# Transposing 8-bit softmax probabilities by DMA in place of TensorE in a one-core attention and LUT-FFN kernel

## Chip, cores and metric

One core of one Trainium2 chip. The metric is device time in microseconds (us), lower is better. "Exp" below is the softmax exponential of one unit, "cast" the widening of its transposed 8-bit values to bf16.

## What is computed

Four sequences of 256 tokens with 256 channels go through a gated cross attention with quantised operands, then through a gated feed-forward net whose weights are looked up in a table of 16 values. Batches are flattened, so all 1024 tokens attend to all 1024 context tokens, in 16 heads of 16 channels.

```python
q = (layernorm(x) @ Wq + bq).reshape(1, B*N, H, hd)          # 1024 tokens, H = 16, hd = 16
k, v = split((ctx @ Wkv + bkv).reshape(1, -1, 2, H, hd))     # 1024 keys
q = fq_sym(q * scale, axis=-1); k = fq_sym(k, axis=-1); v = fq_sym(v, axis=2)
attn = softmax(einsum('bhqd,bhkd->bhqk', q, k), axis=-1)
attn = fq_unsigned(attn, axis=-1)                            # rounded to 0..255 of the row's maximum
out = einsum('bhqk,bhkd->bhqd', attn, v) @ Wp + bp
x = x + tanh(g_xattn[0]) * out
gate, up, down = lut[gate_idx], lut[up_idx], lut[down_idx]   # 688 x 256 and 256 x 688
y = layernorm(x)
x = x + tanh(g_ffn[0]) * ((silu(y @ gate.T) * (y @ up.T)) @ down.T)
```

## The kernel before

Tokens lie on partitions in 8 tiles of 128 (`NT`). A **unit** u = 16 t + h is one head h of one tile t: 128 tokens by 1024 keys, 128 units in all. The engines run programs written out by hand, in order, and meet only in semaphores. One unit goes through these steps:

1. `scores(u)` (L946, TensorE): two matmuls of 512 keys into the PSUM tile `S[u % 2]`, two of which exist, so scores of u + 2 wait for the exp of u (L939).
2. `max_unit(u)` (L699, VectorE): the row extreme of `S` with `accum_out`, into `ebias`. The trace names its output `vTint`.
3. `exp_unit(u)` (L422, ScalarE): exp of 1024 scores, written as 8-bit integers 0 to 255 into `p8[u % 2]`, with the row sum.
4. `transpose_p(u)` (L960, TensorE): groups of four neighbouring 8-bit values are seen as one fp32, so two 128x128 fp32 transposes into the PSUM bank `PT` transpose the unit.
5. `store_pT(u)` (L431, ScalarE; for h = 9 of tiles from 2 on `copy_pT`, L706, VectorE): copy of `PT` to `p8T[u % 4]` in SBUF.
6. The cast (L339, GpSimd): 1024 uint8 values per partition to bf16 in `probsT[u % 4]`.
7. `times_v(u)` (L973, TensorE): eight matmuls of 16 columns into the PSUM bank `O`; TensorE gives it `LAG` = 3 units after the unit's own place (the loop at L1070 to L1083).

Per tile there is work beside the units, at hand-set heads (L187 to L204): at h = `ON` VectorE normalises `O` of the tile before (`onorm`), at `OT` TensorE transposes it into the other half of `PT` within `transpose_p`, at `PROJ` it is projected, at `X1` added to x; `NORM` spreads the second layernorm's 15 small VectorE steps over heads 7 to 14 and at `YT` its result `yn` is transposed. Gate and up matmuls (`GU`, L1032), `TANH`, `SILU` and `DOWN` (L1044) belong to the tile two before. The queries of the next tile are made at `QP` to `QODD`, partly by GpSimd (`quantise_q`).

Weights are decoded during the first 29 units: piece i of 30 is made at unit i - 1. VectorE marks places (`hot`, L669) in an index tile `spread[m % 2]`, TensorE picks (L992, up to 60 small matmuls), ScalarE stores (L446, before the next exp). The index tiles come by the queue of SyncE (SP), in order for matrices m = 0, 1, 2: the 16-bit indices go to DRAM (L240), SP waits until they have landed (`kept`, L242), and eight DMAs of 344 KB bring them back broadcast (L247); for m = 2 SP first waits until the nine pieces of matrix 0 are marked (L245). After that SP issues only the eight stores of the result (L251).

After the last unit come the rest of tile 6 and all of tile 7's feed-forward (from L1085).

## Time and profile before

| | |
|---|---|
| median of 3 runs | 379.8 us (378.74 to 381.66) |
| span of the profiled execution | 381.7 us |
| TensorE matmul busy | 312.3 us (82%) |
| VectorE busy | 293.4 us (77%) |
| ScalarE busy | 253.9 us (67%) |
| GpSimd busy | 181.2 us (47%) |
| mean granted TensorE clock | 0.870 of full speed |

The profiled execution's own time is its span and the little that lies around it; it stands at the upper end of the three runs, 1.9 us above their median. The units run from 52 us (first exp) to 358 us (last). Busy is time in which an engine works on data; a wait counts as idle. The views quoted below are the busy time of each engine by stretches, the chain of waits (what released each step of the work that ended last, followed back), the costliest groups of instructions, the timeline, and what each line waited for.

### The profile page before, as it was taken

The numbers are of one execution on the slowest core, as the hardware profiler recorded it, in microseconds if no ns is written. First come the engines' busy times: TensorE is split into PE (matmuls) and PEld (weight loads), VectorE is DVE, ScalarE is ACT, GpSimd is POOL, SyncE is SP. The second block draws the span as 40 slices with busy tenths as digits, with TensorE's granted clock in tenths as the row PEclk, the third lists the DMA queues.
The fourth block names the chain that finished last, engine by engine and source line by source line (L and its number), as shares of the span: only waits on it lengthen the run. The fifth ranks groups of instructions, "written<-read, shape, count | busy, mean of one in ns | idle before, by whom it ended". The sixth has DMA issues, their size and how long they took to land.

```text
span 381.7 us, 10230 instructions
## 1 busy us (share of the span) xinstructions
PE 312.3 (82%) x4008; PEld 246.6 (65%) x4008; DVE 293.4 (77%) x633; ACT 253.9 (67%) x494; POOL 181.2 (47%) x210
## 2 busy tenths in 40 slices
PE   7766574679099999988979979878897998888887
PEld 7446453567088788766756757666675675666776
DVE  0899492559256799769998998998999899889563
ACT  1186332336145677689879979988987997998611
POOL 5121123239213338345845765674584576555400
PEclk9998758555555799559999999999999999999999
DMA  7799889729910000000000000000000000000000
GB/s 239 233 195 114 117 159 131 114 42 118 126 20 3 3 3 4 2 2 0 3 3 14 2 2 15 3 2 14 2 3 1 15 2 0 16 2 2 15 15 14
DMA packets 6767, 16.87 MB, mean 44 GB/s; under 512 B 1600, under 2 KB 5056, under 8 KB 6336
## 3 DMA queue, kind: packets, MB, share of 16 engines
q1 hardware_dynamic: 4768, 14.78, 23.2%
q10 hardware_dynamic: 1952, 1.44, 1.3%
q8 instruction: 32, 0.52, 0.6%
q14 instruction: 15, 0.12, 0.1%
HBM read 14.11 MB, written 2.11 MB: 42 GB/s over the span
## 4 chain that ended last, share of the span: by engine, by line
PE 49%; issue 16%; DVE 13%; DMA 11%; ACT 7%; SPq 1%; POOL 1%; ACTq 0%; DVEq 0%; POOLq 0%
PE S L946 12%; PE W L992 8%; DMA idx_dram<-idx 8%; PE W L1032 8%; PE PT L960 7%; DVE vTint L699 5%; PE O L973 4%; PE W L1044 4%; ACT p L422 4%; DMA idx_sb<-idx 3%; DVE hot L669 2%; PE W L889 2%; PE S L1032 2%; PE W L1013 2%; DVE yn L748 2%
## 5 line engine op out<-in xcount | busy, mean ns | idle before, releaser
L339 POOL TENSOR_SCALAR probsT<-p8T 128x1024 bf16<-128x1024 uint8 x128 | 133.7, 1046 | 138.6 <-ACT p8T L431 133.0
L699 DVE TENSOR_SCALAR_CACHE_REDUCE vTint<-S 128x1024 bf16<-128x1024 f32 x128 | 155.5, 1219 | 17.4 <-PE S L946 16.3
L422 ACT ACTIVATE p<-S,ebias 128x1024 uint8<-128x1024 f32 x128 | 143.2, 1119 | 26.2 <-DVE vTint L699 25.4
L946 PE MATMUL S<-keysT,queriesT 128*128 128x512 f16 x256 | 86.5, 423 | 12.5 <-ACT p L422 6.7
L431 ACT COPY p8T<-PT 128x512 uint16<-128x512 uint16 x122 | 71.3, 584 | 3.7 <-PE PT L964 2.8
L960 PEld LDWEIGHTS PT<-ident,p 128*128 128x128 f32 x256 | 35.8, 155 | 52.4 <-issue 29.3
L973 PEld LDWEIGHTS O<-vint,probsT 128*128 128x128 bf16 x1024 | 54.8, 118 | 18.3 <-issue 10.3
L960 PE MATMUL PT<-ident,p 128*128 128x128 f32 x256 | 55.9, 304 | 10.6 <-DVE yn L748 7.5
L669 DVE TENSOR_SCALAR hot<-spread,group_sb 128x1280 bf16<-128x1280 bf16 (+3 forms) x60 | 34.5, 615 | 38.7 <-PE W L992 33.4
L973 PE MATMUL O<-vint,probsT 128*128 128x16 bf16 x1024 | 53.1, 178 | 11.7 <-issue 9.6
L992 PE MATMUL W<-pickers,hot 128*128 128x16 bf16 (+1 forms) x1608 | 48.2, 173 | 12.2 <-issue 11.4
L992 PEld LDWEIGHTS W<-pickers,hot 128*128 128x128 bf16 (+1 forms) x1608 | 46.5, 103 | 14.4 <-issue 13.8
L1044 PE MATMUL W<-wd,hT 128*128 128x256 f32 x96 | 24.9, 387 | 6.2 <-DVE queriesT L633 5.6
L946 PEld LDWEIGHTS S<-keysT,queriesT 128*128 128x128 f16 x256 | 18.2, 99 | 16.6 <-ACT p L422 9.6
L1032 PE MATMUL W<-yT,wg 128*128 128x128 f32 x160 | 27.1, 292 | 0.5 <-ACT yT L459 0.5
L422 ACT ACTIVATION_READ_ACCUMULATOR p<-S,ebias 128x1 f32 x128 | 25.6, 200 | 0.0
L1032 PE MATMUL W<-yT,wu 128*128 128x128 f32 x160 | 24.5, 276 | 0.0
L1044 PEld LDWEIGHTS W<-wd,hT 128*128 128x128 f32 x96 | 16.6, 190 | 8.5 <-DVE queriesT L633 6.1
L1032 PEld LDWEIGHTS W<-yT,wg 128*128 128x128 f32 x160 | 21.6, 196 | 0.7 <-ACT yT L459 0.7
L1032 PEld LDWEIGHTS W<-yT,wu 128*128 128x128 f32 x160 | 21.3, 194 | 0.0
L446 ACT COPY wg<-W 128x160 f32<-128x160 f32 (+1 forms) x9 | 2.6, 286 | 22.0 <-PE W L992 21.7
L446 ACT COPY wu<-W 128x160 f32<-128x160 f32 (+1 forms) x9 | 2.6, 286 | 20.7 <-PE W L992 20.7
(130 smaller groups left out, 355.4 us busy)
## 6 DMA issues: line engine op xcount, KB each, us to landing
spread<-idx_dram SPq DMA_DIRECT2D x24, 344.0 KB, 14.0
idx_sb<-idx SPq DMA_DIRECT2D x3, 688.0 KB, 12.6
idx_dram<-idx SPq DMA_DIRECT2D x3, 344.0 KB, 22.7
ctxT_sb<-ctxT SPq DMA_DIRECT2D x2, 512.0 KB, 8.1
x_sb<-x SPq DMA_DIRECT2D x1, 1024.0 KB, 9.6
out<-x SPq DMA_DIRECT2D x8, 128.0 KB, 1.7
wkv_sb<-Wkv ACTq DMA_DIRECT2D x2, 256.0 KB, 6.9
wq_sb<-Wq ACTq DMA_DIRECT2D x1, 256.0 KB, 10.5
```

The costliest lines, as they stand in the source:

```text
L339: pool.tensor_scalar(probsT[u % NB][:, :, :, :].rearrange("p a b c -> p (a b c)"), p8T[u % NB][:, :].bitcast(u8), 1.0, 0.0, ALU.mult, ALU. ...
L422: nc.scalar.activation(p8[u % 2][:, :], S[u % 2][:, :], ACT.Exp, bias=ebias[u % 2][:, :], scale=-1.0, accum_out=psum_of_exp[t % 2][:, h:h ...
L431: nc.scalar.copy(p8T[u % NB][:, :].bitcast(u16), PT[:, 0:BLK * P].bitcast(u16)).then_inc(s["pT_stored"], 1)
L669: last = nc.vector.tensor_scalar(target, source, group_sb[:, v:v + 1], None, ALU.is_equal)
L699: nc.vector.tensor_scalar(unused[:, u % 2, :], S[u % 2][:, :], math.log(PMAX), None, ALU.add, ALU.min, accum_out=ebias[u % 2][:, :]).then_ ...
L748: nc.vector.tensor_scalar(yn[:, :], x1[p % 2][:, :], mv2[:, 0:1], rs[1][:, :], ALU.subtract, ALU.mult).then_inc(s["yn_ready"], 1)
L946: last = nc.tensor.matmul(S[u % 2][:, c * HALF:(c + 1) * HALF], queriesT[t % 2][:, h, :], keysT[:, h // 2, c * HALF:(c + 1) * HALF], start ...
L960: last = nc.tensor.transpose(PT[:, b * P:(b + 1) * P], p8[u % 2][:, b * P * PACK:(b + 1) * P * PACK].bitcast(fp32), ident[:, :])
L973: last = nc.tensor.matmul(O[:, h * D:(h + 1) * D], probsT[u % NB][:, i // PACK, :, i % PACK], vint[:, i, h * D:(h + 1) * D], start=(i == 0 ...
L992: last = nc.tensor.matmul(W[0][0:rows, col:col + IR], hot[i % HOTS][v][:, first:first + rows], pickers[:, v, e, :], start=(v == e == 0), s ...
L1032: last = nc.tensor.matmul(group_bank(p, g)[:, half + j * P:half + (j + 1) * P], w[:, k, c * P:(c + 1) * P], yT[:, k, :], start=(k == 0), s ...
L1044: last = nc.tensor.matmul(W[1][:, 0:C], hT[:, c * P:(c + 1) * P], wd[:, c, :], start=(c == 0), stop=(c == FCH - 1))
```

## The change

- `transpose_p`, `store_pT` and `copy_pT` go. SP issues instead, for each unit, one DMA transpose from `p8[u % 4]`, seen as 512 two-byte pairs, to `p8T[u % 4]`, four blocks of 128x128. `PACK` becomes 2: the key order in `probsT` and in `vint` follows it.
- `p8` gets four buffers instead of two; exp of u waits for the landing of the transpose of u - 4. Each `p8T` buffer has its own landing semaphore; the cast waits for it.
- SP's program: after matrix 2's indices are kept, the loop over units begins; the broadcast of matrix 2 is issued in it behind the transpose of unit 8, and the store of tile t - 3 behind that of unit 16 t + 1.
- `times_v` runs 4 units behind instead of 3. `ON`, `OT`, `PROJ`, `X1` move one head later, `QBIAS` one earlier, `NORM` is pressed into heads 8 to 14. The transposes of `onorm` and `yn` become instructions of their own, with the semaphore `rowsT_ready`.

```diff
-    PACK = 4
+    PACK = 2
+    NP8 = 4
-    LAG = 3
+    LAG = 4
-        p8 = [sb(f"p8_{i}", [P, KEYS], u8) for i in range(2)]
-        p8T = [sb(f"p8T{i}", [P, BLK * P], u32) for i in range(NB)]
+        p8 = [sb(f"p8_{i}", [P, KEYS], u8) for i in range(NP8)]
+        p8T = [sb(f"p8T{i}", [P, BLK, P], u16) for i in range(NB)]
...
-        QP, QBIAS, QMAX_AT, QSCALE, QINV = 1, 4, 4, 6, 7
+        QP, QBIAS, QMAX_AT, QSCALE, QINV = 1, 3, 4, 6, 7
-        ON, OT, PROJ, X1, YT = 3, 4, 5, 6, 14
-        NORM = ((7, 0), (8, 0), (8, 0), (9, 0), (9, 1), ...
+        ON, OT, PROJ, X1, YT = 4, 5, 6, 7, 14
+        NORM = ((8, 0), (8, 0), (8, 1), (9, 0), (9, 1), ...
-        DVE_COPIES = (9,)
+        STORE = 1
+        SPREAD_LAST = 8
@@ sync
                 sp.wait_ge(kept[m], 16)
-                if m >= 2:
-                    sp.wait_ge(s["hot_ready"], len([q for q in PIECES if q[0] <= m - 2]))
-                for v in range(VG):
-                    sp.dma_start(spread[m % 2][v * IR:(v + 1) * IR, :], idx_dram[m, :, :]).then_inc(in_spread[m], 16)
+                if m < 2:
+                    spread_indices(m)
...
+            for u in range(NT * H):
+                sp.wait_ge(s["probs_ready"], u + 1)
+                if u >= NB:
+                    sp.wait_ge(s["probsT_ready"], u - NB + 1)
+                sp.dma_start_transpose(p8T[u % NB][:, :, :], p8[u % NP8][:, :].bitcast(u16)).then_inc(p8T_landed[u % NB], 16)
+                if u == SPREAD_LAST:
+                    sp.wait_ge(s["hot_ready"], len([q for q in PIECES if q[0] == 0]))
+                    spread_indices(2)
+                t, h = divmod(u, H)
+                if t >= 3 and h == STORE:
+                    store(t - 3)
@@ gpsimd
-                pool.wait_ge(s["pT_stored"], u + 1)
+                pool.wait_ge(p8T_landed[u % NB], 16 * (u // NB + 1))
@@ scalar, exp_unit
-                if u >= 2:
-                    act.wait_ge(s["pT_ready"], u - 1)
+                if u >= NP8:
+                    act.wait_ge(p8T_landed[(u - NP8) % NB], 16 * ((u - NP8) // NB + 1))
-            def store_pT(u):
-                if u >= 2 * H and u % H in DVE_COPIES:
-                    return
-                act.wait_ge(s["pT_ready"], u + 1)
-                if u >= NB:
-                    act.wait_ge(s["probsT_ready"], u - NB + 1)
-                nc.scalar.copy(p8T[u % NB][:, :].bitcast(u16), PT[:, 0:BLK * P].bitcast(u16)).then_inc(s["pT_stored"], 1)
@@ tensor
-            def transpose_p(u, rows=None):
-                pe.wait_ge(s["probs_ready"], u + 1)
-                if u:
-                    pe.wait_ge(s["pT_stored"], u)
...
-                for b in range(BLK):
-                    last = nc.tensor.transpose(PT[:, b * P:(b + 1) * P],
-                                               p8[u % 2][:, b * P * PACK:(b + 1) * P * PACK].bitcast(fp32), ident[:, :])
+            def transpose_o(p):
+                pe.wait_ge(s["onorm_ready"], p + 1)
...
+            def transpose_y(p):
+                pe.wait_ge(s["yn_ready"], p + 1)
+                pe.wait_ge(s["oT_stored"], 2 * (p + 1))
...
             gate_up(last_tile - 1, 0)
-            transpose_p(NT * H - 1)
+            times_v(NT * H - 4)
+            gate_up(last_tile - 1, 1)
             times_v(NT * H - 3)
-            gate_up(last_tile - 1, 1)
+            gate_up(last_tile - 1, 2)
             times_v(NT * H - 2)
-            gate_up(last_tile - 1, 2)
+            gate_up(last_tile - 1, 3)
             times_v(NT * H - 1)
```

## Rows read from the trace of the kernel before

**Rows 1.** windows: length; busy PE, PEld, DVE, ACT, POOL; clock; DMA share, GB/s

```profile
124.40:166.50 42.10, 40.32 (x814) 32.50 (x812) 36.32 (x77) 29.16 (x64) 18.90 (x22) 0.78 0.01 3
242.65:274.61 31.96, 27.87 (x273) 21.33 (x274) 28.88 (x64) 28.07 (x55) 20.28 (x24) 1.00 0.02 6
```

**Rows 2.** chain of waits, one step in two tiles: start, duration, what

```profile
242.65 0.96 PE W L1013 x4
...
274.61 0.86 PE W L1013 x4
```

**Rows 3.** groups, 242.65 to 274.61 us: operation | busy us, mean ns | idle

```profile
L699 DVE TENSOR_SCALAR_CACHE_REDUCE vTint<-S 128x1024 bf16<-128x1024 f32 x17 | 20.7, 1220 | 2.1 <-PE S L946 2.1
...
L339 POOL TENSOR_SCALAR probsT<-p8T 128x1024 bf16<-128x1024 uint8 x17 | 17.7, 1045 | 12.7 <-ACT p8T L431 12.1 <-PE O L973 0.5
...
L431 ACT COPY p8T<-PT 128x512 uint16<-128x512 uint16 x15 | 8.8, 586 | 0.3 <-PE PT L964 0.3
...
L960 PE MATMUL PT<-ident,p 128*128 128x128 f32 x32 | 6.3, 280 | 1.5 <-DVE yn L748 1.1 <-ACT p8T L431 0.4
...
L706 DVE COPY p8T<-PT 128x256 uint32<-128x256 uint32 x1 | 0.4, 424 | 0.5 <-PE PT L960 0.5
```

**Rows 4.** timeline of SP's queue: start us, duration, what it issues

```profile
51.19 3.56 SPq L247 DMA_DIRECT2D spread<-idx_dram  x8
54.79 0.43 SPq L240 DMA_DIRECT2D idx_dram<-idx  x1
84.07 4.21 SPq L247 DMA_DIRECT2D spread<-idx_dram  x8
```

**Rows 5.** lines L240, L247 and L251 one after another, from issue to landing

```profile
DMA to landing us min/median/max: 5.3/22.7/24.9
DMA to landing us min/median/max: 5.1/14.0/22.4
DMA to landing us min/median/max: 1.7/1.7/2.8
```

**Rows 6.** timeline of ScalarE: exps of units 5, 8, 14, 16: start, duration

```profile
79.92 1.12 ACT L422 ACTIVATE p<-S,ebias 128x1024 uint8<-128x1024 f32 x1
...
88.93 1.11 ACT L422 ACTIVATE p<-S,ebias 128x1024 uint8<-128x1024 f32 x1 [0.19 <-DVE vTint L699]
...
118.19 1.12 ACT L422 ACTIVATE p<-S,ebias 128x1024 uint8<-128x1024 f32 x1
...
124.45 1.12 ACT L422 ACTIVATE p<-S,ebias 128x1024 uint8<-128x1024 f32 x1
```

**Rows 7.** timeline of TensorE, one unit of the decoding stage

```profile
116.21 1.75 PE L992 MATMUL W<-pickers,hot 128*128 128x16 bf16 x60
117.81 1.01 PE L946 MATMUL S<-keysT,queriesT 128*128 128x512 f16 x2
118.62 0.64 PE L960 MATMUL PT<-ident,p 128*128 128x128 f32 x2
119.05 0.44 PE L973 MATMUL O<-vint,probsT 128*128 128x16 bf16 x8
```

**Rows 8.** waits from 50 to 130 us: waiting line <- releaser: us, times, longest

```profile
PE W L992 <- issue: 11.4, 2, 8.5
...
PE O L973 <- issue: 9.6, 1, 9.6
```

**Rows 9.** windows as in the first group, around the end of matrix 2's broadcast

```profile
104.00:108.00 4.00, 2.32 (x69) 2.05 (x70) 0.28 (x1) 0.28 (x2) 0.00 (x0) 0.50 0.72 87
108.00:112.00 4.00, 4.00 (x82) 3.46 (x81) 2.84 (x6) 1.87 (x6) 1.04 (x1) 0.50 0.02 2
```

**Rows 10.** timeline of TensorE, a pair of scores matmuls in a later tile

```profile
268.12 0.59 PE L946 MATMUL S<-keysT,queriesT 128*128 128x512 f16 x2
```

**Rows 11.** timeline, last exp's end on ScalarE and VectorE's last onorm

```profile
358.22 0.20 ACT L422 ACTIVATION_READ_ACCUMULATOR p<-S,ebias 128x1 f32 x1
...
362.26 0.42 DVE L717 TENSOR_TENSOR onorm<-O,rsum 128x256 f32<-128x256 f32 x1 [3.55 <-PE O L973]
```

85 lines of the change are left out of this document (29 added, 56 removed).

## The prediction

> **What bounds the kernel now.** I read the busy time by windows first. The span falls into a front (to 52 us), a stage with decoding of weights (to about 155 us), the later tiles, and a tail behind the last exp. In the later tiles one tile repeats exactly: the chain of waits has the same step 31.96 us apart [rows 2], so 16 units take 1.99 us each. In that window VectorE is busy 28.88 us, ScalarE 28.07, TensorE 27.87, GpSimd 20.28 [rows 1]: three engines at 87 to 90%, so taking work from one of them gives only what the next one leaves. The groups of that window tell what VectorE still waits for: 2.1 us ahead of the maxima, for scores of TensorE, and 0.5 us ahead of its one copy of `PT` [rows 3]. These waits stand in the light units (heads 15, 0, 1, 2), where the round scores, maximum, exp, scores of u + 2 sets the pace with two `S` tiles, and where ScalarE's copy and TensorE's transposes lie in that round. In units 16 to 31 TensorE is the fullest, 40.32 of 42.10 us, at a granted clock of 0.78 [rows 1]. Around 115 us, at the 1.2 GHz level, its unit is decode, scores, transposes, product with v, without a gap [rows 7], and exps 14 and 16 are 6.26 us apart [rows 6], 3.13 us per unit. DMA matters in this stage only: the waits show TensorE standing 11.4 us and 9.6 us for "issue" [rows 8], no semaphore, while broadcasts are in flight.
>
> **The change, step by step.**
>
> *The later tiles.* Taken away per tile: 32 transposes of TensorE, 6.3 us, with 1.5 us of idle before them; 15 copies of ScalarE, 8.8 us; one copy of VectorE, 0.42 us and 0.5 us of wait [rows 3]. Added: 16 DMA transposes on SP and the 16 engines, which sit at a share of 0.02 there [rows 1]. TensorE falls to about 27.87 - 6.3 = 21.6 us and ScalarE to 19.3 us. VectorE stays at 28.88 - 0.42 = 28.46 us and is the bound. Its idle was 31.96 - 28.88 = 3.08 us. I take the 0.5 away with the copy, let the 2.1 for scores halve to 1.0, since the round in the light units is shorter without the copy ahead of an exp, but still has scores, maximum and exp in it, and leave about 0.5 of small waits and 0.2 for the denser `NORM`. A tile is then 28.46 + 1.0 + 0.7 = 30.2 us, 1.7 less (at most 3.5 less, if all idle goes; at least nothing). From 178.9 us to the last exp at 357.2 are 178.3 / 31.9 = 5.6 tiles: **-9.5 us** (0 to -19.6).
>
> *The DMA transpose: pace and delay.* No row shows one. Two figures matter, the pace T at which they follow one another and the delay L from exp to landing. The nearest rows are a store of 128 KB, as many bytes, which lands 1.7 us after its issue (L251's row), and the second broadcast to be issued as eight DMAs of 344 KB, in flight from 84.07 us [rows 4] to about 107.5 us, where the DMA share falls to 0.02 [rows 9]: 2752 KB in 23.4 us, or 1.1 us for 128 KB. Bound below: T = 0.4 us (an issue of L240 or L247 on SP takes 0.43 to 0.53 us [rows 4]), L = 1.7. Bound above: the four blocks of 128x128 go as four such stores, one after another, 6.8 us each way. A transpose breaks 128 rows of 1 KB into smaller pieces, so I stand a little above the near ends: T = 1.3, L = 1.7 + 1.3 = 3.0 us. T is then hidden under 1.89 us per unit. L is hidden too: the product with v of u stands behind scores of u + 5, which wait for exp of u + 3, three units or some 5.5 us after exp of u; landing 3.0 and cast 1.05 [rows 3] make 4.05. Even in order around the round exp of u, landing, cast, product (0.4), scores (0.6), maximum (1.2), exp (1.1), which reaches unit u + 6, L would have to be over 6.6 us to take more than 6 times 1.89 us. The stores and the wait for `probsT_ready` of four units back cost SP nothing there, as both are long fulfilled.
>
> The Trainium skill has two figures that disagree. In "VectorE: DVE Perf Modes", section "The three transpose paths", a DMA transpose of one 128x128 two-byte block is given 1309 ns against 390 ns on TensorE. Four blocks one after another would by that be 5.2 us per unit, an estimate from that page, and the change a heavy loss. "DMA: Bandwidth & Descriptors", section "Latency and other measured facts", gives a DMA transpose 261 GB/s, which would be 0.5 us for 128 KB. No run here shows either yet.
>
> *Units 0 to 5.* What is moved is SP's wait for matrix 2's indices. It issues them at 54.79 us [rows 4], and they take 22.7 us to land (third landing of L240; the others are 5.3 and 24.9 [rows 5]) behind the broadcast of 51.19 us: 77.5 us. Before, nobody waited for that. Now SP's whole loop stands behind it, so the transpose of unit 0, whose exp is long done, starts at 77.5. Late next are exp of unit 4 (it waits for landing 0) and the product of unit 0, ahead of the decode in unit 4 on TensorE. Landing 0 at 80.5, cast to 81.6, product to 82.1, a decode of 1.6 (start of L992 to start of L946 [rows 7]), then exp 5 at 83.9 instead of 79.92 [rows 6]: **+4.0 us** (L = 1.7: +2.7; L = 6.8: +7.8).
>
> *Decoding units.* Each loses the transposes, 119.05 - 118.62 = 0.43 us of TensorE's 3.13 [rows 7]. Units 6 to 8 give 3 x 0.43 = 1.3 back, so exp 8 is at 91.6, +2.7 against 88.93 [rows 6].
>
> *Matrix 2's broadcast.* SP now issues it behind the transpose of unit 8, at 93.0 instead of 84.07. With its 23.4 us it is in flight until 116.4 us, and transposes 9 to 12 are queued behind it. TensorE can do units 9 to 12 (11 us, and its stand of 9.6 us for "issue" [rows 8] fits in) and then stands at the product of unit 9: landing 117.4, cast 118.5, product 118.9, decode 120.5, exp 14 at 120.7 against 118.19: +2.5; two units later +1.6 against 124.45 [rows 6]. The marks of matrix 2 are wanted only from unit 16 on, so they are in time.
>
> *Units 16 to 31 and the first six of tile 2.* TensorE loses 16 x 0.43 = 6.9 of 40.32 us, so VectorE's 36.32 us [rows 1] become the bound; with the idle of the later tiles added that is some 39 of 42.10 us: **-3 us**; then 1 us more up to 178.9.
>
> *Tail.* From the end of the last exp, 358.4 us, to VectorE's `onorm` at 362.26 [rows 11] are 3.9 us, with transposes, copy, cast and product in it; gate and up matmuls fill TensorE. By DMA it is 3.0 + 1.05 + 0.4 + 0.4 of handing over = 4.9: **+1.0 us**.
>
> *Sum* against the profiled span of 381.7 us: +1.6 - 3.0 - 1.0 - 9.5 + 1.0 = -10.9, so 370.8 us. The median of the runs is 1.9 us below that execution: **369 us**.
>
> **The rivals.**
>
> *A: DMA sets the pace (slower).* Place: SP and the DMA ring. If T is over 1.99 us, every later unit takes T. At 2.4 us, 96 units from 166.5 us take 230 instead of 191 us, +39, 419 us; at 6.8 us all 128 units run from 77.5 us on at that pace, some 960 us. For it: 128 more DMAs, one per unit, on one queue, and small pieces. Against it: 1.1 us for as many bytes at the broadcast's rate, and idle engines. Chance 0.20.
>
> *B: VectorE's idle stays.* If the waits for scores come from the round of the two `S` tiles alone, only copy and its wait go, 0.9 us per tile, -5 us, and the early stage gives back some: about 377 us. For it: the round is 0.6 + 1.2 + 1.1 with handovers, 3.2 us per two units, hardly changed. Against it: exps in light units start right behind a copy. Chance 0.12, most of it within 1%.
>
> *C: the early stage loses more.* Transposes, broadcasts and the stands for "issue" share the DMA rings; if one more stand of 9.6 us [rows 8] falls outside the time in which TensorE waits anyway, 379 us. Chance 0.10.
>
> *D: TensorE's clock.* It is granted 1.00 in the later tiles at 27.87 us busy, and 0.78 in units 16 to 31 [rows 1]. With 6.3 us less to do it could fall to the 1.2 GHz level, where a pair of scores takes 1.01 us [rows 7] instead of 0.59 [rows 10]. By that ratio, 1.7, TensorE would need 21.6 x 1.7 = 36.7 us per tile, 4.7 over 31.96; times 5.6 tiles +26, some 405 us. It decides from a ratio of 1.5 on. Against it: no single wait of TensorE grows long in a tile. Chance 0.05.
>
> **How the numbers follow.** Forecast 0.53, A 0.20, B 0.12, C 0.10, D 0.05. 1% of the median is 3.8 us, about what a measurement of this kernel can tell from no change (its three runs spread over 2.9 us). Faster by over 1%: the forecast and a little of B and C, 0.57. Same: 0.15. Slower: A, D and the ends of C, 0.28. The forecast's own range is 360 to 376 us: below, all of VectorE's idle gone; above, L and VectorE's idle at their poor ends. To hold 8 in 10 it reaches over B, C and D to 406 and leaves out nearly all of A.
>
> **What the profile would show.** A DMA transpose with landing near 3 us and issues that follow at under 1.9 us; the tile's period at 30.2 us, with VectorE at 94% or more and TensorE near 21 us busy at clock 1.00; exp 4 and the cast of unit 0 waiting for DMA until about 80 us; SP's second big broadcast at 93 us and casts 9 to 12 bunched behind its end; the last `onorm` 4.9 us after the last exp. If exps wait for DMA in the later tiles, it is A; if VectorE still waits 2 us per tile for scores, B; if the clock row falls under 1.00 there, D.

## The result and the profile after

| | before | after |
|---|---|---|
| median (lowest to highest), 4 runs each | 379.29 us (378.74 to 381.66) | 397.43 us (395.2 to 398.87) |
| ratio, 95% interval | | 1.048 [1.043, 1.053], slower |
| span of the profiled execution | 381.7 us | 395.0 us |
| TensorE / VectorE busy | 312.3 / 293.4 us | 292.6 / 289.6 us |
| ScalarE / GpSimd busy | 253.9 / 181.2 us | 199.3 / 181.3 us |
| mean granted TensorE clock | 0.870 | 0.801 |

The spans of the two profiled executions lie 13.3 us apart, the medians 18.1. The execution of after with the span of 395.0 took 396.8 us, 1.8 more than its span and 0.7 less than its median; with the same 1.8 (its own time is not on record), that of before would be one of 383.5 us, 4.2 above its median, and 13.3 + 4.2 + 0.7 is 18.2. (The description before the prediction took the span of 381.7 for the run's time; with the 1.8 on top, it stands further above the median than it says.) What follows accounts for the 13.3. Ratios here and below leave disturbed runs out and are therefore not always the quotient of the medians printed beside them.

First, what the page of the profile says of engines, clock and queues in 40 slices of the span, and of the new instructions.

```profile
PE 292.6 (74%) x3752; PEld 222.6 (56%) x3752; DVE 289.6 (73%) x627; ACT 199.3 (50%) x372; POOL 181.3 (46%) x210
...
PEclk9998756555555569557889899699899879989989
DMA  7779889733995222234233325324522422524400
```

TensorE lost 20 us of work and ScalarE 55, yet the span grew. No engine is near full. The clock row has a dip (6, 7, 8) in most of the later tiles. The later tiles' DMA digits are 2 to 5: with the transposes the DMA engines are busy about a third of the time there (0.36 in the window of four tiles below).

The transposes themselves, by their source line: durations on SP in ns (min/median/max), then issue to landing.

```profile
L263 SPq DMA_TRANSPOSE p8T<-p x128: 1188/1190/7562, 79.6 to 368.5; - x128
...
DMA to landing us min/median/max: 2.3/2.4/21.9
```

One issue takes SP 1.19 us at best, which bounds the pace (forecast T: 1.3), and the transpose lands after 2.4 us (forecast L: 3.0). The 21.9 is one that is queued behind a broadcast, as SP's timeline of the early stage shows:

```profile
56.77 0.43 SPq L247 DMA_DIRECT2D idx_dram<-idx  x1
79.59 17.66 SPq L263 DMA_TRANSPOSE p8T<-p  x9
97.31 3.81 SPq L240 DMA_DIRECT2D spread<-idx_dram  x8
101.21 110.17 SPq L263 DMA_TRANSPOSE p8T<-p  x41
```

ScalarE's timeline has the two exps that waited for such a landing, of units 4 and 13 (the last bracket is the wait and its releaser):

```profile
82.06 1.11 ACT L442 ACTIVATE p<-S,ebias 128x1024 uint8<-128x1024 f32 x1 [6.66 <-DMA p8T<-p]
...
123.17 1.11 ACT L442 ACTIVATE p<-S,ebias 128x1024 uint8<-128x1024 f32 x1 [5.21 <-DMA p8T<-p]
```

The steady window. The four tiles between the exps of units 48 and 112, as before (first) and after (second): start and end, length, busy PE, PEld, DVE, ACT, POOL, clock, DMA share, GB/s.

```profile
201.09:328.67 127.58, 111.22 (x1090) 85.03 (x1089) 115.50 (x253) 112.28 (x217) 81.12 (x93) 1.00 0.02 6
```

```profile
207.50:337.84 130.34, 101.84 (x964) 75.25 (x963) 113.37 (x249) 85.71 (x157) 81.70 (x94) 0.92 0.36 70
```

A tile takes 32.6 us instead of 31.9, though VectorE has 0.5 us less to do in it. Its idle grew. How far two such figures of one profiled execution each can be compared is told by kernels below whose later tiles are built alike: 32.58, 32.79 and 33.00 us (after, experiments 10 and 7), 32.31 and 32.80 (6 and 11), 31.95 and 31.02 (5 and 8). The group row of the maxima, 243 to 275 us, answers to [rows 3]:

```profile
L700 DVE TENSOR_SCALAR_CACHE_REDUCE vTint<-S 128x1024 bf16<-128x1024 f32 x17 | 20.8, 1221 | 4.4 <-PE S L937 4.1
```

Ahead of the maxima VectorE waits 4.4 us in this tile, 4.1 of it for scores, twice the 2.1 of before; over all four tiles its waits for scores are 11.0 us against 7.6. The forecast had this wait halve. Where it sits is told by the interval between the exp of head h and the next one, means of tiles 3 to 6 (worked out from the starts of the exps on ScalarE's timeline; heads not shown differ by under 0.5 us either way):

| us behind the exp of head | 5 | 6 | **7** | 8 | 9 | 10 |
|---|---|---|---|---|---|---|
| before | 1.57 | 1.96 | **2.01** | 1.74 | 1.60 | 2.41 |
| after | 1.60 | 1.91 | **4.12** | 2.06 | 1.60 | 1.92 |

One interval per tile grew by 2.1 us. TensorE's timeline there, heads 6 and 7 of one tile, after:

```profile
282.63 1.03 PE L937 MATMUL S<-keysT,queriesT 128*128 128x512 f16 x2 [1.08 <-ACT p L442]
283.46 0.41 PE L964 MATMUL O<-vint,probsT 128*128 128x16 bf16 x8
283.72 2.05 PE L995 MATMUL W<-wp_sb,oT 128*128 128x256 f32 x4
285.56 0.75 PE L1014 MATMUL W<-yT,wg 128*128 128x128 f32 x4
286.15 0.61 PE L1014 MATMUL W<-yT,wu 128*128 128x128 f32 x4
286.60 0.59 PE L937 MATMUL S<-keysT,queriesT 128*128 128x512 f16 x2
```

and VectorE's maximum behind it, with the windows around it:

```profile
287.23 1.23 DVE L700 TENSOR_SCALAR_CACHE_REDUCE vTint<-S 128x1024 bf16<-128x1024 f32 x1 [0.94 <-PE S L937]
...
280.00:284.00 4.00, 2.73 (x31) 1.80 (x32) 3.52 (x9) 3.12 (x8) 3.06 (x3) 0.81 0.34 77
284.00:288.00 4.00, 4.00 (x25) 3.47 (x25) 2.35 (x5) 1.39 (x4) 1.71 (x3) 0.77 0.60 79
```

Two things meet. The projection (L995) was moved from head 5 to head 6, where a gate and up group (L1014) already stood, so both now lie between two pairs of scores. And the clock falls to the 1.2 GHz level just there: the pair of scores at 282.63 takes 1.03 us and the next 0.59, and the projection takes 2.05. In the tile of before the projection took 1.03 us at 274.45 and a pair of scores stood between it and the gate matmuls. TensorE is full from 284 to 288 us while VectorE, the bound, is busy 2.35 us of the 4.

Where the 13.3 us of the profiled pair lie, by the starts of the exps:

| stretch | before to after | forecast |
|---|---|---|
| up to exp 0 (nothing of the change acts yet) | 51.83 to 53.93: +2.1 | 0 |
| exp 0 to exp 16 | +5.3 (exp 5 +3.4, exp 8 +3.8, exp 14 +6.2, less the 2.1) | +1.6 |
| exp 16 to exp 32 | -2.9 | -3.0 |
| exp 32 to exp 127 | +5.6 | -10.5 |
| behind exp 127 | 24.5 to 27.7: +3.2 | +1.0 |

The table's last stretch in rows of ScalarE, GpSimd and VectorE, which answer to [rows 11]:

```profile
368.27 0.19 ACT L442 ACTIVATION_READ_ACCUMULATOR p<-S,ebias 128x1 f32 x1
...
372.90 1.04 POOL L359 TENSOR_SCALAR probsT<-p8T 128x1024 bf16<-128x1024 uint8 x1 [3.18 <-DMA p8T<-p]
...
374.46 0.42 DVE L712 TENSOR_TENSOR onorm<-O,rsum 128x256 f32<-128x256 f32 x1 [5.71 <-PE O L964]
```

From the exp's end at 368.46 to `onorm` are 6.0 us where 4.9 were forecast: the last transpose, issued at 368.5, landed after 4.4 us instead of 2.4.

### The profile page after: what moved, and what is told of

The parts are those of the page before. It is cut to its first block, busy times and chain, and to the rows that moved or that the text cites. A ratio compares the mean times of both kernels' runs of the same rounds, so it can differ in the third digit from the quotient of the medians.

```text
span 395.0 us, 9602 instructions
## 1 busy us (share of the span) xinstructions
PE 292.6 (74%) x3752; PEld 222.6 (56%) x3752; DVE 289.6 (73%) x627; ACT 199.3 (50%) x372; POOL 181.3 (46%) x210
## 4 chain that ended last, share of the span: by engine, by line
PE 31%; issue 20%; DVE 20%; DMA 18%; POOL 6%; SPq 2%; ACT 2%; POOLq 0%; DVEq 0%
DMA idx_dram<-idx 14%; DVE vTint L700 11%; PE S L937 9%; PE W L1014 7%; PE W L995 4%; DMA idx_sb<-idx 3%; PE W L983 3%; POOL probsT L359 3%; PE W L1026 2%; PE O L964 2%; SPq L240 2%; PE W L880 2%; POOL x_sb L345 2%; DVE nt L747 2%; ACT p L442 1%
## 5 line engine op out<-in xcount | busy, mean ns | idle before, releaser
L937 PE MATMUL S<-keysT,queriesT 128*128 128x512 f16 x256 | 92.4, 449 | 35.0 <-ACT p L442 27.9
L964 PEld LDWEIGHTS O<-vint,probsT 128*128 128x128 bf16 x1024 | 46.9, 101 | 52.4 <-POOL probsT L359 23.5
L670 DVE TENSOR_SCALAR hot<-spread,group_sb 128x1280 bf16<-128x1280 bf16 (+3 forms) x60 | 36.8, 655 | 44.3 <-PE W L983 36.9
L964 PE MATMUL O<-vint,probsT 128*128 128x16 bf16 x1024 | 46.1, 172 | 18.4 <-POOL probsT L359 14.9
L983 PEld LDWEIGHTS W<-pickers,hot 128*128 128x128 bf16 (+1 forms) x1608 | 46.9, 104 | 22.4 <-issue 21.9
L1014 PE MATMUL W<-yT,wg 128*128 128x128 f32 x160 | 29.3, 311 | 2.8 <-DVE hT L763 2.4
L1014 PEld LDWEIGHTS W<-yT,wg 128*128 128x128 f32 x160 | 26.2, 218 | 7.2 <-DVE hT L763 2.9
L1014 PE MATMUL W<-yT,wu 128*128 128x128 f32 x160 | 26.4, 291 | 0.0
L1026 PEld LDWEIGHTS W<-wd,hT 128*128 128x128 f32 x96 | 17.6, 195 | 11.6 <-DVE queriesT L634 7.3
L1014 PEld LDWEIGHTS W<-yT,wu 128*128 128x128 f32 x160 | 23.2, 209 | 0.0
L474 ACT ACTIVATE hT<-W 128x256 f32<-128x256 f32 x20 | 7.6, 381 | 21.7 <-PE W L1014 21.7
L291 POOL TENSOR_SCALAR idx<-idx_sb 128x1376 bf16<-128x1376 int32 x3 | 4.2, 1413 | 24.4 <-DMA idx_dram<-idx 14.2
L995 PE MATMUL W<-wp_sb,oT 128*128 128x256 f32 x32 | 14.9, 616 | 0.3 <-ACT oT L463 0.3
L529 DVE BATCH_NORM_STATS2 stats<-x_sb 128x6 f32<-128x256 f32 x8 | 2.7, 413 | 12.1 <-DMA x_sb<-x 12.1
## 6 DMA issues: line engine op xcount, KB each, us to landing
idx_sb<-idx SPq DMA_DIRECT2D x3, 688.0 KB, 13.3
x_sb<-x SPq DMA_DIRECT2D x1, 1024.0 KB, 10.8
```

The lines of the kernel that those rows point to most:

```text
L670: last = nc.vector.tensor_scalar(target, source, group_sb[:, v:v + 1], None, ALU.is_equal)
L937: last = nc.tensor.matmul(S[u % 2][:, c * HALF:(c + 1) * HALF], queriesT[t % 2][:, h, :], keysT[:, h // 2, c * HALF:(c + 1) * HALF], start ...
L964: last = nc.tensor.matmul(O[:, h * D:(h + 1) * D], probsT[u % NB][:, i // PACK, :, i % PACK], vint[:, i, h * D:(h + 1) * D], start=(i == 0 ...
L983: last = nc.tensor.matmul(W[0][0:rows, col:col + IR], hot[i % HOTS][v][:, first:first + rows], pickers[:, v, e, :], start=(v == e == 0), s ...
L995: last = nc.tensor.matmul(W[1][:, 0:C], oT[:, k, :], wp_sb[:, k, :], start=(k == 0), stop=(k == CC - 1))
L1014: last = nc.tensor.matmul(group_bank(p, g)[:, half + j * P:half + (j + 1) * P], w[:, k, c * P:(c + 1) * P], yT[:, k, :], start=(k == 0), s ...
```

## The experiments

Medians are of 4 to 10 runs. Kernels were run in four batches; before had medians of 378.69 (1 to 4), 382.22 (5 to 8), 382.44 (9 to 12) and 377.66 us (13 to 15), so kernels of different batches are compared by their ratio to before. "Tile" is the mean period from exp 48 to exp 112 in the profiled execution, "head 7" the interval of the table above. Experiments 4 and 15 leave the transposition out, so their product with v is another one and they compute a different result: they are there for their time only.

| | kernel | median us | ratio to before | tile us | head 7 us |
|---|---|---|---|---|---|
| | before | 379.3 | 1 | 31.90 | 2.01 |
| | after | 397.4 | 1.048 [1.043, 1.053] | 32.58 | 4.12 |
| 1 | after, light TensorE filler | 392.1 | 1.038 [1.030, 1.045] | 32.51 | 2.92 |
| 2 | before, moved slots only | 391.0 | 1.034 [1.027, 1.040] | 33.70 | 3.56 |
| 3 | before, DMA transposes beside | 379.4 | 1.001 [0.997, 1.006] | 31.87 | 2.00 |
| 4 | after, no transpose at all | 385.9 | 1.020 [1.014, 1.026] | 33.05 | 4.22 |
| 5 | after, slots of before | 396.7 | 1.039 [1.030, 1.048] | 31.95 | 1.67 |
| 6 | after, gate and up later | 389.8 | 1.020 [1.008, 1.032] | 32.31 | 2.79 |
| 7 | after, broadcast 2 on ScalarE's queue | 395.1 | 1.035 [1.026, 1.045] | 33.00 | 4.56 |
| 8 | 5 and 7 | 391.0 | 1.025 [1.017, 1.033] | 31.02 | 1.58 |
| 9 | 6 and filler at heads 2, 4, 5 | 386.5 | 1.019 [1.010, 1.029] | 31.98 | 1.62 |
| 10 | after, broadcasts in pieces | 389.7 | 1.028 [1.015, 1.041] | 32.79 | 4.23 |
| 11 | 6 and 10 | 385.6 | 1.011 [0.991, 1.030] | 32.80 | 2.87 |
| 12 | 9 and 10 | 379.8 | 0.999 [0.994, 1.004] | 31.73 | 1.61 |
| 13 | 12 with better slots | **373.5** | **0.986 [0.979, 0.993]** | 30.35 | 1.61 |
| 14 | 13, pieces of matrix 1 earlier | 373.9 | 0.990 [0.986, 0.994] | 30.14 | 1.61 |
| 15 | 14, no transpose at all | 360.8 | 0.954 [0.948, 0.961] | 30.35 | 1.61 |

### 1. Filler on TensorE

Filler is eight matmuls on constants whose result nobody reads.

```diff
                     if not first:
                         beside(t, h)
+                    if u >= 2 * H and h != 3:
+                        for i in range(8):
+                            nc.tensor.matmul(O[:, C:C + P], identb[:, :], identb[:, :], start=True, stop=True)
```

> The changed kernel, with 8 matmuls of 128 columns on constant tiles at the end of each unit's turn on TensorE from unit 32 on (not in head 3), written to a free part of the bank of O. About 0.45 us per unit, as much work as the removed transposes were; they depend on nothing and nobody waits for them. Theory (TensorE, idler than before, is granted half its clock for 3.4 to 6.8 us once or twice per tile, at heads 5 to 7, where it has most to do, and that costs some 2 us per tile): the granted clock is 1.00 from about 200 us on, the interval behind the exp of head 7 falls from 4.1 to about 2.3 us, the kernel is 6 to 12 us faster than the changed one, about 387 us. Rival (the order of work in heads 6 and 7 costs it, the clock only follows): TensorE has more to do, the kernel stays at 397 us or above. Rival (DMA traffic slows the engines): no change, 397 us.

392.05 us. The page's clock row, where that of after had a dip per tile:

```profile
PEclk9998856555555699659999999999999999999999
```

The clock of the four tiles is 1.00 and the interval of head 7 falls from 4.12 to 2.92 us, but the tile only from 32.58 to 32.51: the filler, about 0.6 us in each of 15 units, presumably costs elsewhere what the clock gives back, which no run separates. So the dips go with part of that interval. The rest, 2.9 against 2.0, is there at full clock. The total fell from a ratio of 1.048 to 1.038, with intervals that touch.

### 2. Only the moved slots, in the kernel before

```diff
-    LAG = 3
+    LAG = 4
-        QP, QBIAS, QMAX_AT, QSCALE, QINV = 1, 4, 4, 6, 7
+        QP, QBIAS, QMAX_AT, QSCALE, QINV = 1, 3, 4, 6, 7
-        ON, OT, PROJ, X1, YT = 3, 4, 5, 6, 14
-        NORM = ((7, 0), (8, 0), (8, 0), ...
+        ON, OT, PROJ, X1, YT = 4, 5, 6, 7, 14
+        NORM = ((8, 0), (8, 0), (8, 1), ...
-        ACT_FIRST = (4,)
+        ACT_FIRST = (5,)
...
+            times_v(NT * H - 4)
```

> The kernel before, transposes on TensorE and copies kept, with only the moved places of the change: LAG 4, ON, OT, PROJ, X1 one head later, QBIAS one earlier, the pressed NORM, in the tail the products as in the changed kernel's order. Theory (clock and early stage are the cause): within 3 us of the kernel before, 379 to 382 us. Rival (the projection now in the same head as a gate-up pair delays scores by 1 to 2 us per tile): 6 to 12 us slower, about 388 us.

390.95 us, 12.3 over before's 378.69, with TensorE's transposes and the copies all in place. TensorE's timeline at the same place in the tile:

```profile
280.38 1.94 PE L1013 MATMUL W<-wp_sb,oT 128*128 128x256 f32 x4
282.15 0.61 PE L1032 MATMUL W<-yT,wg 128*128 128x128 f32 x4
282.60 0.61 PE L1032 MATMUL W<-yT,wu 128*128 128x128 f32 x4
283.05 0.59 PE L946 MATMUL S<-keysT,queriesT 128*128 128x512 f16 x2
```

The same row of projection, gate and up in front of the scores, and the projection at nearly twice its 1.03 us. In the window of the same four tiles the clock is 0.96:

```profile
201.73:336.54 134.81, 117.52 (x1090) 87.85 (x1089) 115.29 (x253) 112.83 (x216) 81.24 (x93) 0.96 0.02 5
```

A tile is 33.70 us. Of the 1.8 us that a tile grew, 1.55 lie behind the exp of head 7. The slots alone cost 12.3 us of median where the change cost 18.1, a ratio of 1.034 against 1.048. Some dips come with the slots too, so the missing transposes are not the only thing that goes with a lower clock.

### 3. DMA transposes beside the kernel before

```diff
+            for u in range(2 * H, NT * H):
+                n = u - 2 * H
+                sp.wait_ge(s["probs_ready"], u + 1)
+                if n >= NB:
+                    sp.wait_ge(landed[u % NB], 16 * (n // NB))
+                sp.dma_start_transpose(side[u % NB], p8[u % 4][:, :].bitcast(u16)).then_inc(landed[u % NB], 16)
```

The other edits give `p8` four buffers, let exp of u wait for the landing of u - 4 and put the stores where the changed kernel has them. Nobody uses what these transposes write.

> The kernel before, complete, with a DMA transpose of each unit from 32 on beside it, written to a spare tile that nobody reads; exp waits for the landing of four units back only so that the source isn't overwritten, and the stores stand as in the changed kernel. Theory (the DMA transposes are hidden and disturb nobody): within 1% of before, 379 to 381 us. Rival (the small packets of the DMA transposes slow the other engines' access to SBUF or TensorE's code): 5 us or more slower, with longer times of one cast, exp or maximum in the later tiles.

379.36 us, 1.001 [0.997, 1.006]. Window and issue row:

```profile
200.76:328.23 127.47, 111.08 (x1090) 84.96 (x1089) 115.47 (x253) 112.28 (x217) 81.11 (x93) 1.00 0.32 72
```

```profile
vT<-p SPq DMA_TRANSPOSE x96, 2.4
```

96 DMA transposes at 2.4 us to landing raise the DMA share from 0.02 to 0.32 and change no engine's time. As traffic, the transposes cost the later tiles nothing.

### 4. After, without any transpose

```diff
-                sp.dma_start_transpose(p8T[u % NB][:, :, :], ...
-                pool.wait_ge(p8T_landed[u % NB], 16 * (u // NB + 1))
+                pool.wait_ge(s["probs_ready"], u + 1)
-                                   p8T[u % NB][:, :, :]....bitcast(u8), 1.0, ...
+                                   p8[u % NP8][:, :], 1.0, ...
-                    act.wait_ge(p8T_landed[(u - NP8) % NB], ...
+                    act.wait_ge(s["probsT_ready"], u - NP8 + 1)
```

> The changed kernel with the DMA transposes left out: the cast reads the untransposed 8-bit values directly, so the product with v is another one, and all else stays (SP still goes through its loop for broadcast and stores). Nobody waits for a landing. Theory (early stage and tail pay for landings, later tiles for the clock): exp 4 comes right behind exp 3 and exps 13 on lose no time behind matrix 2's broadcast, so 7 to 10 us less there and 2 to 3 in the tail; the dips of the clock in the later tiles stay, with the interval behind head 7 at about 4 us: about 386 us. Rival (late landings cost the later tiles too): the later tiles fall under 31 us each and the kernel under 380 us.

385.86 us. A tile stays at 33.05 us with head 7 at 4.22, so the later tiles are slow without any DMA in them: it is the slots, together with a clock of 0.87 there, lower still than the 0.92 of after. Against after, exp 13 is at 111.8 instead of 123.2 and exp 32 at 164.2 instead of 172.5. Of the 10.8 us between the two spans, 8.3 are there by exp 32; the later tiles give none of the rest, and the stretch behind exp 127 gives 3.4 (24.4 against 27.7 us). So what the transposes cost lies in the early stage and the tail.

### 5. After, with the slots and lag of before

> The changed kernel, DMA transposes kept, with the slots of the kernel before: LAG 3, ON 3, OT 4, PROJ 5, X1 6, QBIAS 4 and the wider NORM. Landing 2.4 and cast 1.05 us then stand against two units and a scores step. Theory (the moved slots cost 1.8 us per tile in the later tiles, 12 us in all, as the kernel with these slots alone showed): some 10 us less than the changed kernel, 387 us, with the interval behind head 7 near 2.0 us. Rival (with LAG 3 the products now wait for landings, the reason to move them): TensorE waits for casts in every tile, tiles of 33 us or more, 397 us or over. Rival (the clock costs it in any order): the dips at heads 5 to 7 stay and only 3 us come back.

The edit is that of experiment 2 backwards, on after. 396.72 us, against the 387 that I had worked out: a miss. Head 7 is repaired (1.67 us), but head 10 takes 3.53. Waits from 250 to 315 us:

```profile
PEld O L964 <- POOL probsT L359: 11.8, 11, 2.4
...
PE O L964 <- POOL probsT L359: 7.0, 6, 1.9
```

At a lag of 3 the product with v waits for the cast up to 2.4 us, and with it the scores behind it on TensorE. The prediction's margin, 4.05 us from exp to cast against 5.5 us for three mean units, was for a lag of 4 and took all units as equally long; a lag of 3 takes one unit away, and some units here last 1.5 us (heads 2 and 5). What the fourth unit of lag is worth in the later tiles stays open: experiment 8 has the same later tiles, at a clock of 0.99 instead of 0.93, with head 10 at 2.77 us and a tile of 31.02.

The early stage was slower too, exp 32 at 177.6 against 172.5. TensorE's timeline shows where:

```profile
125.83 0.38 PE L964 MATMUL O<-vint,probsT 128*128 128x16 bf16 x8 [18.46 <-POOL probsT L359]
```

That is the product of unit 9, whose transpose lands behind matrix 2's broadcast, at 124.7 us (after: 123.1). With a lag of 3 it stands one unit earlier in TensorE's program, so exp 14 comes 6.1 us behind that landing, at 130.8, where after has 3.4. These 2.7 us and the landing's 1.5 give the 4.3 by which exp 14 is late, and most of the 5.0 at exp 32. My forecast had no term for this.

### 6. After, gate and up one head later

```diff
-        GU = (0, 2, 6, 7, 9, 10)
-        TANH = (3, 7, 10)
-        SILU = (5, 6, 8, 9, 11, 14)
+        GU = (0, 2, 7, 8, 10, 11)
+        TANH = (3, 8, 11)
+        SILU = (5, 6, 9, 9, 12, 14)
```

> The changed kernel with only the gate-up matmuls of blocks 2 to 5 one head later (heads 7, 8, 10, 11, with their tanh and silu steps), so that the projection at head 6 stands alone. LAG 4 and all other moved slots stay. Theory (projection and a gate-up pair in one head, ahead of the next scores, are what the moved slots cost): the interval behind head 7 falls from 4.1 to under 3 us and the kernel is 5 to 10 us faster than the changed one, 389 us. Rival (the pressed NORM or the late normalisation cost it): no change, 397 us.

389.82 us, ratio 1.020 instead of 1.048. Head 7 goes from 4.12 to 2.79 us; part of it reappears at heads 9 (1.60 to 2.15) and 12 (2.43 to 3.04), at the latter because GU now meets the first down group, as experiment 13 tests. Taking the gate group out of the projection's head is worth 2.8% by the ratios, the largest gain of any single edit here that keeps all of the computation. In the profiled execution exp 32 to exp 127 take 189.1 us, as in before, where after took 194.7. But only 1.1 of these 5.6 us lie in the four steady tiles; 3.2 lie in exps 32 to 48, where the clock is 0.99 instead of 0.79, and 1.3 behind exp 112. And the same edit on top of experiment 10 (experiment 11) shortens head 7 alike, 4.23 to 2.87 us, and exp 32 to exp 127 by 0.7 us only. So what is shown of this edit is the interval of head 7; how much of the 2.8% is the collision and how much the clock is not separated.

### 7. Matrix 2's broadcast on another queue

```diff
                 if u == SPREAD_LAST:
-                    sp.wait_ge(s["hot_ready"], ...)
-                    spread_indices(2)
@@ scalar, after beside(t, h)
+                    if u == SPREAD_LAST:
+                        act.wait_ge(kept[2], 16)
+                        act.wait_ge(s["hot_ready"], len([q for q in PIECES if q[0] == 0]))
+                        for v in range(VG):
+                            act.dma_start(spread[0][v * IR:(v + 1) * IR, :], idx_dram[2, :, :]).then_inc(in_spread[2], 16)
```

SP's wait for `kept[2]` is gone as well, so its loop starts at once.

> The changed kernel with SP's wait for matrix 2's indices taken out of the way of the unit loop; ScalarE waits for them behind unit 8's work and issues the eight broadcasts on its own queue. Theory (early stage: transposes 0 to 3 stood behind that wait, 9 to 12 behind the broadcast in one ring): exp 4 comes 2 to 6 us earlier, exp 13 another 5 us earlier, since on a ring of its own a transpose needs a few us instead of 22; the kernel is 5 to 8 us faster than the changed one, 390 us. Rival (the 16 engines are shared whatever the queue): transposes 9 to 12 still land at the broadcast's end, gain of exp 4 only, 395 us.

395.1 us. Waits from 88 to 125 us:

```profile
POOL probsT L356 <- DMA p8T<-p: 21.5, 2, 17.6
...
PE W L985 <- issue: 11.5, 1, 11.5
```

The transposes stand on SP, the broadcast on ScalarE, and the cast still waits 17.6 us for one. In after the same wait was 19.95 us. So here a queue of its own did not carry the small transfers past the 2752 KB issued before them. The Trainium skill, in "DMA: Bandwidth & Descriptors", section "Issuing engines are not separate DMA queues", says that DMAs started by different engines run on the same 16 DMA engines and interleave. The run agrees with the shared engines; of an interleaving that brings a small transfer through early it shows little, 17.6 against 19.95 us. Exp 4 came 3.5 us earlier (78.61), as SP no longer waits.

### 8. Experiments 5 and 7 together

> Old slots with LAG 3 and the broadcast of matrix 2 on ScalarE's queue together. If both causes are apart from each other, their gains add: 10 + 7 us, 380 us, level with the kernel before. If old slots bring the products to wait for landings, it stays over 390 us.

390.99 us against 380 worked out: a miss again. The tile is 31.02 us, the best up to here, at a clock of 0.99 although neither transposes nor filler are on TensorE. The total shows little of it: exp 32 is at 177.9 us, as late as in experiment 5.

### 9. Experiment 6 with filler only at heads 2, 4 and 5

> The changed kernel with the later gate-up places of the earlier run, and 8 matmuls of 128 columns on constants, which nobody waits for, at the end of TensorE's turn in heads 2, 4 and 5 from unit 32 on, where it stood idle ahead of the dips. The two kernels to compare differ in the filler alone. Theory (the clock falls because TensorE is idle in the light heads, and costs what is left behind head 7): no dip in the later tiles, interval behind head 7 near 2.0 instead of 2.8 us, tiles near 31 us, 4 to 7 us less than 389.8. Rival (the dips cost little, as TensorE has slack): 388 to 391 us.

The filler of experiment 1 under the condition `u >= 2 * H and h in (2, 4, 5)`. 386.45 us, 1.019 against 1.020 of experiment 6: the total shows no gain by the ratios, which overlap. In the profiled execution the clock of the four tiles is 0.96 instead of 0.92 and no dip lies at head 7, whose interval is down to 1.62; the tile is 31.98 instead of 32.31.

### 10. The broadcasts in pieces

```diff
-                sp.wait_ge(kept[m], 16)
                 if m < 2:
-                    spread_indices(m)
+                    sp.wait_ge(kept[m], 16)
+                    spread_indices(m, range(VG) if m == 0 else range(2))
@@ behind the transpose of u
+                if u < VG - 2:
+                    spread_indices(1, [u + 2])
                 if u == SPREAD_LAST:
+                    sp.wait_ge(kept[2], 16)
                     sp.wait_ge(s["hot_ready"], ...)
-                    spread_indices(2)
+                if SPREAD_LAST <= u < SPREAD_LAST + VG:
+                    spread_indices(2, [u - SPREAD_LAST])
```

> The changed kernel with SP's queue reordered only: two pieces of matrix 1's broadcast before the unit loop and one behind each of the transposes of units 0 to 5, the wait for matrix 2's indices moved behind unit 8, and the pieces of matrix 2's broadcast one by one behind the transposes of units 8 to 15. Theory (the early loss is one of order in one ring): no transpose stands behind more than a piece (some 3 us), exp 4 comes right behind exp 3, exp 13 at about 113 us instead of 123, exp 32 some 8 us earlier: 389 us. Rival (TensorE's stands for issue fill the time anyway): exp 32 gains under 3 us, 395 us.

389.67 us, 1.028. SP's timeline, transposes (L263) and pieces (L240) in turn:

```profile
93.48 1.19 SPq L263 DMA_TRANSPOSE p8T<-p  x1
94.73 0.57 SPq L240 DMA_DIRECT2D spread<-idx_dram  x1
96.03 1.19 SPq L263 DMA_TRANSPOSE p8T<-p  x1
97.27 0.57 SPq L240 DMA_DIRECT2D spread<-idx_dram  x1
```

Exp 4 is at 68.1 us (after 82.1, before 73.7), exp 13 at 102.5 (after 123.2, before 115.1), exp 32 at 168.2 (after 172.5). The two exps' long waits for a landing are gone, though the longest landing is still 12.4 us where it was 21.9; the expectation had some 3. But exp 16 is at 124.2, as in before: of the 20.6 us won at exp 13, 7.6 are left three units later, and 4.3 at exp 32. TensorE's timeline has what took them, two stands for "issue", in which it waits for nothing that the profile shows, between exps 14 and 16:

```profile
111.03 0.58 PE L941 MATMUL S<-keysT,queriesT 128*128 128x512 f16 x1 [6.35 <-issue]
...
123.44 0.49 PE L987 MATMUL W<-pickers,hot 128*128 128x16 bf16 x12 [7.68 <-issue]
```

The DMA share is 1.52 and 1.40 during them. No engine but GpSimd does more than 1.6 us of work in either, and exps 14 to 16 take 18.9 us where they took 5.3 in after, so these 14.0 us stand on the path. In after one such stand of 9.2 us, up to 115.97, fell into the time before the landing at 123.1, so it cost nothing there. So the pieces win much less than the landings they free, as the rival in this run's expectation had it, if not as far.

### 11 and 12. Pieces and slots, then the filler too

> SP's reordered queue and the later gate-up places together, DMA transposes and LAG 4 kept. If early stage and slots are separate causes, their gains add: 397.4 - 8 - 7.6 = 382 us, within 1% of the kernel before. If they share a cause, 388 us.

> Both of the former and the filler in heads 2, 4 and 5. If early stage, slots and clock are all there is to the loss, this is what the forecast described: 376 to 379 us, level with the kernel before or a little faster, with tiles near 31 us. If the DMA transposes cost the later tiles in another way, it stays over 382 us.

385.58 and 379.81 us, of one batch. The windows of 200 to 330 us of the one and of the other:

```profile
200.00:330.00 130.00, 100.87 (x949) 73.25 (x948) 114.89 (x247) 84.19 (x155) 80.24 (x93) 0.92 0.36 69
```

```profile
200.00:330.00 130.00, 101.94 (x1092) 76.05 (x1090) 115.96 (x253) 87.97 (x161) 82.05 (x95) 0.99 0.40 72
```

With 24 filler matmuls in each tile the clock goes from 0.92 to 0.99; a tile is 1.1 us shorter, the filler included. (The same step from experiment 6 to 9 gave 0.3 us.) Experiment 11 was expected at 382 us. Its ratio, 1.011 [0.991, 1.030], is too wide to tell it from 10, 6 or before. Experiment 12 is level with before: the pieces, the slots and the clock together undo the 4.8%.

### 13. Better slots

```diff
-        GU = (0, 2, 7, 8, 10, 11)
-        TANH = (3, 8, 11)
-        SILU = (5, 6, 9, 9, 12, 14)
+        GU = (0, 2, 7, 8, 9, 10)
+        TANH = (3, 8, 10)
+        SILU = (5, 6, 9, 9, 11, 14)
```

> The kernel with all three repairs, but gate-up blocks 4 and 5 back at heads 9 and 10 (blocks 2 and 3 stay at 7 and 8). Theory (the interval behind head 12 grew from 2.25 to 3.5 us because block 5 at head 11 holds the down matmuls of head 12): that interval falls under 2.7 us, tiles fall from 31.7 to about 31 us, 3 to 5 us less than 379.8: 376 us. Rival (the wait only moves to head 9, where VectorE's silu steps now stand just ahead of block 4): 380 us.

373.48 us, ratio 0.986 [0.979, 0.993]: 0.7 to 2.1% faster than before, with all of the computation in it. Window of the four tiles:

```profile
198.33:319.72 121.39, 99.51 (x1059) 74.53 (x1058) 111.74 (x249) 85.52 (x156) 80.54 (x93) 0.99 0.43 75
```

The tile is 30.35 us, where the forecast of the change had 30.2, though not by its split: VectorE is busy 111.7 of 121.4 us, 92%, against 87% in after. That is 27.9 us per tile, 0.5 under the forecast's 28.46, and of its 2.4 us of idle 1.7 are waits for scores, where the forecast had 1.0. Experiment 12 had 3.53 us at head 12; this one has 2.34.

### 14 and 15. The early stage once more

> The former, with the pieces of matrix 1's broadcast two at a time behind the transposes of units 0 to 2 instead of one at a time behind 0 to 5. Theory (VectorE waited 12.5 us for that broadcast in the early stage, since its last pieces waited for exp 5): exps 5 and 8 come up to 5 us earlier, 2 to 4 us less than the former: 373 us. Rival (TensorE's stands for issue hold units 5 to 8 anyway): no change.

> The former with the DMA transposes left out: the cast reads the untransposed 8-bit values, so the product with v is another one, and nobody waits for a landing. It shows the price of the landings when nothing else is in the way. Theory (landing 2.4 us and issue 1.2 us are hidden under LAG 4 in the later tiles): the same within 3 us, the difference in the early stage and the tail. Rival (landings still hold products up): 5 us or more faster, with tiles under 30.5 us.

In 14 the pieces of matrix 1 go two at a time behind units 0 to 2. It has no gain over 13 (0.990 against 0.986), and exps 5 and 8 came later instead of earlier (81.0 and 89.2 us against 75.2 and 88.4). Experiment 15 takes the transposes out of 14 as experiment 4 did out of after. Windows from exp 0 to 16 and from 16 to 32 of 14 (first) and of 15 (second):

```profile
52.13:123.52 71.39, 44.84 (x1088) 34.53 (x1085) 40.91 (x69) 23.44 (x50) 29.70 (x36) 0.52 1.02 115
123.52:168.25 44.73, 40.88 (x794) 30.28 (x793) 37.76 (x79) 23.34 (x51) 20.16 (x23) 0.58 0.23 47
```

```profile
51.14:114.00 62.86, 43.12 (x1078) 33.83 (x1076) 42.56 (x69) 23.47 (x50) 30.36 (x36) 0.61 0.72 98
114.00:155.67 41.67, 37.91 (x794) 28.98 (x793) 36.37 (x79) 23.16 (x51) 21.11 (x23) 0.70 0.01 3
```

The later tile is the same with and without transposes (30.14 and 30.35 us), so there issue and landing are hidden entirely at a lag of 4. Of the 13.8 us between the spans (373.5 and 359.7), 8.5 arise from exp 0 to exp 16 and 3.1 up to exp 32, and 1.0 before exp 0; the rest, 1.2, is what is left of the later tiles and the tail. In that stage DMA is full (share 1.02) and the clock lower (0.52 and 0.58 against 0.61 and 0.70). TensorE's longest stand for "issue" is 12.3 us in 14 and 6.2 in 15, and from 50 to 156 us its stands sum to 25.1 and 17.0 us. They could carry up to 8 of the 12 us; how much the stands, the clock and the landings carry was not separated, and stays open.

## Why the prediction was wrong

**DMA pace and delay: right.** T was 1.19 us against 1.3, L 2.4 against 3.0. Rival A, that DMA sets the pace, did not come; experiment 3 shows the transposes at no cost beside the whole kernel. Four blocks at the 1309 ns that the Trainium skill gives one in "VectorE: DVE Perf Modes", section "The three transpose paths", would be 5.2 us, an estimate from that page. Measured, the whole unit takes 1.19 us to issue and lands in 2.4. The page's price, added up, does not hold for four blocks in one instruction. That L is hidden held at a lag of 4 (experiments 14 and 15). At 3, products wait for casts up to 2.4 us (experiment 5). (The bound on L in the round of six units is 7.0 us by the terms listed there, not 6.6; nothing hangs on it.)

**Units 0 to 5: right.** Exp 5 +3.4 net of the 2.1 that came ahead of the change, against +4.0, by the wait that was named. **Exp 8**: +3.8 net against +2.7. The 1.3 us that units 6 to 8 were to give back, 0.43 each, did not come: from exp 5 to exp 8 were 9.37 us, where before had 9.01.

**Matrix 2's broadcast: mechanism right, size off.** SP's broadcast began at 97.3 us (forecast 93.0), a transpose behind it landed after 21.9 us, and exp 13 waited for it. Exp 14 is at +6.2 net against +2.5, exp 16 at +5.3 against +1.6. Of the 3.7 us too few, 2.2 are the later start (97.3 less the 2.1 of shift is 95.2) and 1.4 the time in flight: from the broadcast's issue to the landing of the transpose behind it were 25.8 us (123.1 less 97.3), where I had 24.4. That more would be lost here was rival C.

**Units 16 to 31: the size right, by luck.** -2.9 us against -3.0, but not because VectorE became the bound. TensorE was to fall by 6.9 us to some 33; it is still the fuller one, 38.1 us busy of 40.7 against VectorE's 37.2, as its clock went from 0.77 to 0.67 there (windows from exp 16 to exp 32).

**The later tiles: wrong, and this decides.** The forecast was -10.5 us and it came to +5.6, an error of 16.1 us. The whole sum missed the span by 24.2 (395.0 less 370.8): 2.1 ahead of the change, 3.7 up to exp 16, 0.1, these 16.1, and 2.2 in the tail. The step that failed is that of the tile: "30.2 us", with "0.2 for the denser `NORM`" as the only price of the moved slots. Removals were priced row by row; that `PROJ` moves into head 6, where `GU` has a group, was read in the diff and priced at nothing. TensorE had spare time in the tile as a whole, but between two pairs of scores it has only what one unit gives. Experiment 2 shows the price: the moved slots alone make before 3.4% slower, 12.3 us, with 1.55 of the 1.8 us per tile behind head 7. Experiment 6, which takes the gate and up group out of the projection's head, shortens that interval by 1.3 us and gives 2.8% back, though not by the steady tiles alone; and experiment 13, which only moves gate and up blocks 4 and 5 one head earlier, takes 1.4 us from the tile of experiment 12. The tile of 30.2 us could be had: with slots that fit and the clock kept, it is 30.35 and 30.14 us (experiments 13 and 14). That it agrees so closely is in part luck, since VectorE does 0.5 us less and waits 0.7 longer for scores than the forecast had.

**Rival D, the clock: half right.** I gave it 0.05, as a fall to the 1.2 GHz level for whole tiles. It falls for 3.4 or 6.8 us about once per tile (mean 0.92), mostly at heads 4 to 7, where projection, gate and up lie, and so lengthens just the interval that the slots had made critical. "No single wait of TensorE grows long in a tile" did not protect against it. It is a contributor, of a size that is not pinned down: with filler the tile is 1.1 us shorter between experiments 11 and 12, 0.3 between 6 and 9, and 0.1 between after and 1, and no pair's total differs clear of noise. Experiments 5 and 8, whose later tiles are the same code at 0.93 and 0.99, are 0.9 us per tile apart. Nor do the missing transposes settle the clock: experiment 2 has dips with all transposes on TensorE, and 8 has 0.99 without any.

**Rival B, idle stays:** it named the wait for scores, which did not stay but grew (7.6 to 11.0 us in four tiles), by another cause.

**Tail: direction right, size off.** `onorm` 6.0 us behind the last exp against 4.9. SP's timeline has a store issued at 369.73 us, right behind the last transpose, and that transpose landed after 4.4 instead of 2.4 us; yet in experiments 1 and 13 the store is issued just as close behind and the transpose lands after 2.4 us, so the store alone does not explain it. All of the 3.2 us comes with the transposes: in experiment 4, without them, the tail is 24.4 us, as in before. In experiment 1, with transposes and a clock of 1.00 there, it is 25.3, +0.8 where the forecast had +1.0. In after part of the tail is at a lower clock, 0.70 in this window:

```profile
373.00:377.00 4.00, 2.42 (x18) 2.33 (x19) 1.93 (x5) 0.62 (x2) 0.95 (x1) 0.70 0.00 0
```

**Range.** 397.4 lies far above the forecast's own 360 to 376 us, and below the 406 only since the range was stretched over the clock's rival, not for the reason that it came. That it is inside is luck.

**What stays open:** why the clock falls at these heads and in experiment 2, and how much of the later tiles' loss it carries; what in the early stage costs 12 us once transposes run there (experiments 14 and 15), and why TensorE's stands for "issue" are longer there; and why the last transpose of after lands after 4.4 us.
